# The order of DVE's and PE's work within a step of a software-pipelined stage of attention and routing

## The diff under test

In PE's step both pairs of Grams of chunk c + 1 are issued ahead of the convolution of chunk c - 1, and the transposes of tokens come after it. In DVE's step, `scale_features(c)` is moved from behind the residual of chunk c - 1 to the beginning. No instruction is added or removed, and ACT's order stays.

```diff
@@ PE, step(c)
                 if chosen is not None:
                     rank_tiles(1, chosen, len(batch_tiles(chosen)))
+                if c + 1 < CHUNKS:
+                    gram_pair(c + 1, 0)
+                    gram_pair(c + 1, 1)
                 if 1 <= c <= CHUNKS:
                     conv_tiles(c - 1)
-                if c + 1 < CHUNKS:
-                    gram_pair(c + 1, 0)
                 if ready is not None:
                     turn_tokens(ready, 0)
-                if c + 1 < CHUNKS:
-                    gram_pair(c + 1, 1)
-                if ready is not None:
                     turn_tokens(ready, 1)
@@ DVE, step(c)
                 new, turned_k, chosen = (batch_at(c, lag) for lag in (2, 4, 5))
+                if c < CHUNKS:
+                    scale_features(c, c % 2)
                 if 1 <= c <= CHUNKS:
                     add_products(c - 1)
                 if chosen is not None:
                     place_best(choice, 1, chosen, batch_tiles(chosen))
                 if 1 <= c <= CHUNKS:
                     add_residual(c - 1)
-                if c < CHUNKS:
-                    scale_features(c, c % 2)
-                elif turned_k is not None:
+                if c >= CHUNKS and turned_k is not None:
                     choose(turned_k)
                 if new is not None:
                     scale_tokens(new)
```

## The program it belongs to

```python
x = x + _L0_conv_ref(_ln_c(x), ...)     # 1x1 convolution
t = t + _L0_ffn_ref(_ln_t(t), ...)      # top-2 mixture of 8 experts
x = x + _L1_conv_ref(_ln_c(x), ...)     # dilated convolutions, attention, w6
t = t + _L1_ffn_ref(_ln_t(t), ...)      # top-1 mixture of 8 experts
```

```python
def _attn(feat):
    a = feat / (norm(feat, axis=1) + EPS_ATTN)
    a = relu(einsum('bcn,bdn->bcd', a, a))          # the Gram
    return a / (sum(a, axis=1) + EPS_ATTN)
x_5 = einsum('bcd,bdn->bcn', _attn(xf), xf)
x_6 = einsum('bcd,bdn->bcn', _attn(x_0), xf)
return _cbr(x_0 + x_5 + x_6, w6)
...
logits = _ln_t(t) @ Ws + bs                         # then softmax and argmax: one expert of 8
```

## Baseline

| | |
|---|---|
| median of 3 runs | 848.56 us (848.2 to 848.8) |
| profiled execution, its own time | 849.73 us |
| its span in the trace | 848.0 us |
| mean granted TensorE clock | 0.829 |
| PE busy | 631.0 us, 74% |
| DVE busy | 468.8 us, 55% |
| ACT busy | 440.5 us, 52% |
| merged stage, 506 to 695 us | PE 149.7, ACT 97.0, DVE 92.1, POOL 39.7 us busy, granted clock 0.84 |
| PE's wait for `scale_features` in it | 23.3 us, 15 times |

### Profiler output for the unedited kernel

How to read it: one execution, slowest core, us unless ns; L and a number is a source line. 1 busy time by engine, 2 the same in 40 slices (tenths; PEclk the granted TensorE clock), 3 DMA queues, 4 the chain that set the end, 5 groups by cost and what they waited for, 6 DMA issues and landing times.

```text
span 848.0 us, 18596 instructions
## 1 busy us (share of the span) xinstructions
PE 631.0 (74%) x4431; PEld 537.2 (63%) x4432; DVE 468.8 (55%) x1677; ACT 440.5 (52%) x1590; POOL 387.8 (46%) x530
## 2 busy tenths in 40 slices
PE   3888830079999997087999938788888741799994
PEld 2566730079999997033455527777777741799993
DVE  4588761047777776799114542455555434255562
ACT  2566621059988996044523235455555520466662
POOL 4067777747888888564100000013233244266663
PEclk9856555579999999578999966899899875799997
DMA  6611112123333331664101156012233043333330
GB/s 240 204 42 53 55 55 80 51 68 93 94 91 88 90 92 54 221 191 152 44 1 43 44 163 197 28 50 77 89 95 118 33 149 108 94 109 104 100 99 9
DMA packets 71805, 79.94 MB, mean 94 GB/s; under 512 B 11844, under 2 KB 57800, under 8 KB 71492
## 3 DMA queue, kind: packets, MB, share of 16 engines
q1 hardware_dynamic: 61044, 55.95, 22.3%
q0 software_dynamic: 10704, 23.33, 8.2%
HBM read 43.36 MB, written 36.34 MB: 94 GB/s over the span
## 4 chain that ended last, share of the span: by engine, by line
PE 34%; DVE 13%; issue 5%; DMA 2%; ACT 2%; POOL 2%; SPq 1%; DVEq 0%; POOLq 0%; ACTq 0%
PE ps L1233 10%; PE ps L1071 5%; PE ps L1087 5%; DVE gu_y L1650 3%; PE ps L1158 2%; DVE stat L1299 2%; PE ps L1160 1%; PE ps L1260 1%; PE ps L1192 1%; PE ps L1193 1%; POOL out L630 1%; PE ps L1243 1%; DVE H L1596 1%; PE ps L1165 1%; DVE X L1576 1%
## 5 line engine op out<-in xcount | busy, mean ns | idle before, releaser
L1071 PE MATMUL ps<-xT,uT 128*128 128x128 f32 x1288 | 174.6, 279 | 0.4
L1071 PEld LDWEIGHTS ps<-xT,uT 128*128 128x128 f32 x1288 | 159.6, 195 | 3.1 <-issue 2.5
L626 POOL DMA_INDIRECT expert_results<-O,dest x105 | 106.1, 1011 | 32.8 <-issue 28.1
L1233 PE MATMUL ps<-gu_y,gram_dn 128*128 128x98 f32 x512 | 83.3, 340 | 23.4 <-DVE gu_y L1650 23.3
L1233 PEld LDWEIGHTS ps<-gu_y,gram_dn 128*128 128x128 f32 x512 | 81.0, 253 | 26.4 <-issue 26.1
L1063 PE MATMUL ps<-ident,XB 128*128 128x128 f32 x161 | 45.1, 280 | 69.8 <-DMA XB<-expert_slots 69.8
L600 POOL DMA_INDIRECT expert_slots<-pads,pos x12 | 13.0, 1086 | 172.4 <-DVE pos L1413 169.3
L1515 DVE SCALAR_TENSOR_TENSOR hid<-ps,uT,gate 128x128 f32<-128x128 f32 x210 | 63.9, 346 | 49.5 <-ACT gate L773 48.4
L756 ACT ACTIVATE xT<-ps 128x128 f32<-128x128 f32 x161 | 45.6, 283 | 75.1 <-PE ps L1063 63.3
L779 ACT ACTIVATE hid<-ps,uT 128x128 f32<-128x128 f32 x224 | 64.0, 369 | 34.5 <-PE ps L1071 34.5
L589 POOL DMA_INDIRECT expert_slots<-travel,pos x56 | 53.8, 961 | 49.4 <-DVE pos L1413 32.7
(11 more groups left out here) (275 smaller groups left out, 1308.7 us busy)
## 6 DMA issues: line engine op xcount, KB each, us to landing
XB<-expert_slots SPq DMA_DIRECT2D x56, 130.0 KB
XB<-expert_slots SPq DMA_DIRECT2D x105, 66.0 KB
travel<-expert_results SPq DMA_DIRECT2D x14, 448.0 KB, 4.5
tokens<-X SPq DMA_DIRECT2D x7, 448.0 KB, 5.4
travel<-attention_x SPq DMA_DIRECT2D x32, 98.0 KB
travel<-attention_xf SPq DMA_DIRECT2D x32, 98.0 KB
gu_y<-in_wtab SPq DMA_DIRECT2D x1, 3088.0 KB, 16.6
X<-in_x SPq DMA_DIRECT2D x1, 2688.0 KB, 9.1
```

Of the source, the lines that this page charges most:

```text
L626: po.indirect_dma_start(out=results, out_offset=bass.IndirectOffsetOnAxis(ap=dest[u][:, 0:1], axis=0), in_=O[u % OUT_SLOTS][:, :], in_offs ...
L1071: ins = mm(ps[2 + u % 4][:, c * BLK:(c + 1) * BLK], WB[u % W_SLOTS][:, c * P:(c + 1) * P], xT[u % 2][:, :], start=True, stop=True)
L1233: ins = mm(ps[4][:, at * NPIX:(at + 2) * NPIX], gram[u][:, 4 * b + 2 * k + i, :], xs_cols[u][:, cols:cols + 2 * NPIX], start=k == 0, stop= ...
```

## Timing with the edit

The kernel now needs 3.5% more time.

The changed kernel takes 879.02 us (878.4 to 881.35, median of 4) against 848.68 us (848.2 to 852.38) of the kernel before: the ratio is 1.0353, 95% interval 1.0318 to 1.0387. It is slower, by 30 us. The span of the profiled execution is 876.5 us against 848.0.

A forecast was written before the change was run, and what follows sets the result against it. The prediction took a loop through ACT as the bound, 23.6 us for two chunks against 21.4: five pairs cost 11 us, the last apply 3, the first four chunks win about 6, net +8, so 857 us, between 846 and 868.

The forecast's parts named there:

- The direction: Merged stage: DVE blocks on its chunk's ReLUs before adding products, the new loop goes through ACT; slower given 0.79.
- The loop's length: Two chunks of the merged stage: 13.8 us in an even step plus 9.8 in an odd, 23.6 against 21.4.
- the term for sixteen ReLUs and a copy: Odd step, after the transposes and their copy: sixteen ReLUs at 0.25 us with one more copy, 4.8 us.
- PE's clock matters less: PE in the merged stage: a half-speed apply with Grams behind it can delay an odd chunk's convolution; no size given.
- The five pairs: Five pairs of chunks in the merged stage, each at 23.6 against 21.4 us, cost 11 us.
- The first chunks: First four chunks, with little token work on ACT, win about 6 us.
- The end: Last apply, now behind an addition and a convolution, costs another 3 us.
- The rival on the other side: ReLUs always end before the products: fifteen chunks each lose about 3 us of wait, about 805 us; faster given 0.15.

## Afterwards

### Why the prediction was right in direction and too small in size

**The main cause.** The change placed work that waits for the ReLUs of the next chunk ahead of work that was ready. DVE stood at `scale_features` for 69.7 us in 15 waits between 510 and 710 us (12.4 of them there before as well). In every second step finished apply products lay behind that wait: one apply was over at 617.1, and its products were added at 625.45. In the steps between, the addition came within 0.8 us of the apply's end, so the wait cost little there. PE stood at the second Gram pair for 18.1 us while the convolution stood behind it; in these steps the addition came later still, and the convolution waited another 0.7 us for it. The next ReLUs on ACT in turn wait for what that convolution feeds, so the three engines form one loop: 26.2 us for two chunks instead of 21.4. With the scaling just behind the addition of products, and PE's convolution back ahead of the Grams, so that neither block exists, the kernel took 829.4 us, against 848.3 before and 879.0 changed. With the addition alone put back ahead of the scaling it took 860.7 us.

**The direction: right.** The prediction said that DVE would block on the ReLUs before it adds the products, and that the new loop would run through ACT. DVE's move alone took 883.7 us. Moving 2.4 us of normalisation out from between the ReLUs of the changed kernel shortened two chunks by 2.3 us, nearly all in the half that starts with the even step's convolution (13.6 us, then 11.4), and brought the kernel to 861.5 us. Both show that loop. The Trainium skill, in "Trainium Architecture — The Big Picture", section "Inside one NeuronCore", says that each engine has an instruction stream of its own and meets the others only through semaphores. The trace agrees: the addition, ready since the apply ended at 617.1, ran at 625.45, behind a scaling that waited for ACT.

**The loop's length: right only at a full clock.** The prediction summed 23.6 us for two chunks, 13.8 in the even half and 9.8 in the odd one. With matmuls for nothing in PE's gaps and a granted clock of 1.00, the changed kernel took 22.9 us in the steady stretch: 13.6 from the even step's convolution to the odd one's, and 9.3 for the other half. In that other half the term for sixteen ReLUs and a copy was 4.8 us, where its own parts make 4.5 (16 times 0.25, and 0.5) and the trace has 4.4. The path there was not quite the one forecast either: the chain goes through PE's apply, logits and Grams, which ended within 0.2 us of DVE's addition.

**The step that failed: "PE's clock matters less".** In the changed kernel the clock of the steady stretch was not the 0.91 of before but 0.75, and two chunks took 26.2 us instead of the 23.6 forecast. The five pairs thus lost 23.9 us and not 11, which is 12.9 of the 20.5 us between the 8 us forecast and the 28.5 us that the span grew. In an odd step PE idled 2.1 us ahead of the ranks and the first Gram pair, while it waited for the ranks' input, and 2.0 us behind them (2.9 in most of these steps), while it waited for the ReLUs. What followed ran at the low one of the two levels, 1.2 instead of 2.4 GHz: the convolution in 1.65 us instead of 0.94, the apply in up to 6.1 us instead of 3.6. The even half kept its 13.6 us. The other half, from the odd step's convolution to the even one's, grew to 12.6 us from the 9.3 at a full clock, as the slow apply, the logits (1.3 us) and the Grams (2.0 us) stand in front of the convolution there: the ReLUs were over at 606.9, the apply at 609.5, the Grams at 612.6. The prediction saw a half-speed apply only as a possible delay of one convolution and gave it no term in the sum. The matmuls in the gaps brought the kernel from 879.0 to 860.7 us, so some 18 of the 30 us go with the clock. That is no share apart from the order of waits, which makes the gaps: at the low clock (0.79), moving the normalisation saved 17.5 us as well, and the two savings cannot both be taken from the 30. By the Trainium skill, "TensorE: Matmul & The Clock Gate", section "The HAM clock gate (the "warmup" mystery)", the clock has two levels and follows how busy PE has been of late. The trace agrees: extra matmuls in the gaps were all that differed between 0.75 and 1.00.

**The first chunks: half of what was forecast.** 6 us were to be won before chunk 4 is scaled, and 3.3 were. The changed kernel's first convolution stood behind Grams whose load landed at 522.87, and so began at 526.3 instead of 521.3; that wait for a transfer was missing from the sum. With PE's move alone it began at 527.25 and chunk 4 was scaled 14.7 us late.

**The end: 3 us forecast, 7.9 lost.** The last apply starts 6.0 us after its scaling starts, behind an addition, a convolution and two sets of transposes at the low clock, instead of 1.6. The step before it, from the scaling of chunk 14 to that of chunk 15, took 16.6 us instead of 12.9; the sum, with its five pairs up to chunk 14 and its last apply, had no term for it.

**The parts don't add.** DVE's move alone cost 33 us, PE's move alone 40 us, both together 30. What PE's move costs depends on where DVE scales: 40 us with the scaling behind the residual as before (850.5 to 890.2), 31 us with it just behind the addition (829.4 to 860.7), and nothing that is clear of the noise with it first (883.7 to 879.0), where the convolution waits for DVE's late addition anyway. Each move puts the Grams in series with something: with the transposes that ACT waits for when only DVE's part is changed, with the convolution that DVE waits for when only PE's is. In the second case PE's wait for the ReLUs is 1.4 us in all, so the Grams' own 2.0 us in each step, PE's longer gaps and the slower matmuls behind them are what its 40 us can come from. How much of each part alone is clock and how much order was not separated; the matmuls in PE's gaps were tried only in the whole change.

**The rival on the other side**, that ReLUs always end before the products, at 805 us: in the steady stretch it happened in every second step only (ReLUs over at 606.9, apply at 609.5), and in the others the ReLUs ended over 6 us behind the apply (623.4 against 617.1). The direction it pointed at exists, though: without the two blocks it was 829.4 us.

### What to carry to other kernels

When work is hoisted to the front of an engine's step to start it sooner, look up what it waits for and what is already ready behind it: a wait hoisted ahead of ready work stalls everything behind it, and if the engine waited for feeds on that work, a loop closes. Here the hoist on DVE cost 33 us at the very front; one place later, behind the ready work that the other engines wait for, it won 19 us, with PE's order the same in both. And sum a loop that passes through PE at both clock levels: a change that lengthens PE's gaps can pay again in the matmuls behind them.

### What the runs showed of the hardware that was not expected

- Matmuls for nothing made the kernel faster: 22 in each odd step raised the granted clock of 555 to 665 us from 0.75 to 1.00 and took 18 us off.
- PE's busy time says little of its load: with DVE's move alone PE was busy for 88.8 of 110 us at a clock of 0.71, with 667 matmuls; the kernel before had 91.8 us with 866.
- Gaps of 2 to 3 us went with a fall to the low level. In the changed kernel's step at 619 us the Grams behind a single gap of 2.06 us already started 0.21 us apart instead of 0.11; in the four other odd steps of the steady stretch the fall came only behind the first Gram pair, with a gap of 2.9 us. The convolution behind took 1.65 us in all five, against 0.94 with the gaps filled. The kernel before fell too: an apply that came after a gap of 1.98 us took 7.0 us, the next one, after 0.83 us, 3.78.
